# Routing by ranks, one bias product per bank, and a new order in every engine's queue of an adaLN RWKV and mixture-of-experts block

## The diff under test

Routing ranks the eight logits of a token by comparing all pairs (64 comparisons a token, ties broken by a matrix `edge` that is zero below the diagonal and 1.2e-38 from it on), instead of finding the largest, masking it and finding the largest again. Attention's bias is written to a whole bank of 512 columns by one product, both banks before the first token's product. The queues of TensorE, ScalarE and VectorE are put in a new order in all chunks; ScalarE changes its activation table four times a chunk in the middle chunks instead of twice. The memory operations of SyncE and GpSimd's queue are as before. The diff, cut to the start of the queues, ScalarE's loop, the bias and the routing:

```diff
             nc.scalar.preload_act_table_set(SILU_SET)
             tanh_r(c0, 0)
...
-            part_mix(c1, 2)
-            tanh_r(c0, 1)
+            add_bias(c1, 1)
             split_up(0)
-            add_bias(c1, 1)
+            split_up(1)
             state_falls(c1, 0)
-            add_bias(c1, 2)
-            add_bias(c1, 3)
             nc.scalar.preload_act_table_set(EXP_SET)
             state_exponentials(c1, 0)
+            add_bias(c1, 2)
             state_falls(c1, 1)
+            add_bias(c1, 3)
             output_falls(c1)
             state_exponentials(c1, 1)
-            split_up(1)
+            normalise2(c0)
             output_exponential(c1, 2)
-            output_exponential(c1, 3)
-            normalise2(c0)
-            normalise1(c2)
             affine2(c0, 0)
             affine2(c0, 1)
+            output_exponential(c1, 3)
+            normalise1(c2)
+            reciprocal_seed(c1)
             affine1(c2, 0)
-            reciprocal_seed(c1)
-            affine1(c2, 1)
             logits_out(c0)
             nc.scalar.preload_act_table_set(SILU_SET)
             tanh_r(c1, 0)
+            tanh_r(c1, 1)
             silu(c0, 0)
-            tanh_r(c1, 1)
+            affine1(c2, 1)
             part_mix(c2, 0)
             part_mix(c2, 1)
+            part_mix(c2, 2)
             silu(c0, 1)
...
             for n in range(2, 6):
                 affine1(nxt, 0)
                 nc.scalar.preload_act_table_set(SILU_SET)
                 tanh_r(cur, 0)
+                affine1(nxt, 1)
                 logits_out(prev)
-                affine1(nxt, 1)
+                part_mix(nxt, 0)
+                silu(prev, 0)
+                bias_top(cur)
                 tanh_r(cur, 1)
-                silu(prev, 0)
-                part_mix(nxt, 0)
+                silu(prev, 1)
                 part_mix(nxt, 1)
-                silu(prev, 1)
-                bias_top(cur)
-                part_mix(nxt, 2)
                 gap_out(prev)
                 add_bias(nxt, 0)
+                part_mix(nxt, 2)
                 add_bias(nxt, 1)
                 silu(prev, 2)
+                state_falls(nxt, 0)
+                nc.scalar.preload_act_table_set(EXP_SET)
+                state_exponentials(nxt, 0)
                 comb_out(prev)
-                state_falls(nxt, 0)
+                state_falls(nxt, 1)
+                nc.scalar.preload_act_table_set(SILU_SET)
                 silu(prev, 3)
+                output_falls(nxt)
                 silu(prev, 4)
                 nc.scalar.preload_act_table_set(EXP_SET)
-                state_exponentials(nxt, 0)
-                state_falls(nxt, 1)
+                state_exponentials(nxt, 1)
                 add_bias(nxt, 2)
-                output_falls(nxt)
-                state_exponentials(nxt, 1)
+                normalise2(cur)
                 add_bias(nxt, 3)
-                normalise2(cur)
                 output_exponential(nxt, 2)
                 output_exponential(nxt, 3)
...
                         pe.wait_ge(bias_done, c.batch + 1)
-                if c.n == 1:
-                    pe.wait_ge(x1_done, k + 1)
-                elif c.n:
-                    pe.wait_ge(x2_done, 2 * (c.n - 2) + k + 1)
+                    if c.n == 1:
+                        pe.wait_ge(x1_done, 2)
+                    elif c.n:
+                        pe.wait_ge(x2_done, 2 * (c.n - 1))
+                    for dst in yo:
+                        nc.tensor.matmul(dst[:, :], bias_pick[:, :], bias_hl[:, :].unsqueeze(1).to_broadcast([P, 2, H]),
+                                         start=True, stop=False, skip_group_check=True)
                 for t in (2 * k, 2 * k + 1):
-                    dst = yo[k][:, (t % 2) * H:(t % 2 + 1) * H]
-                    nc.tensor.matmul(dst, bias_pick[:, :], bias_hl[:, :], start=True, stop=False)
                     for kc in range(KH):
-                        last = nc.tensor.matmul(dst, rw[:, kc, t * P:(t + 1) * P], WoG[:, kc, :],
-                                                start=False, stop=(kc == KH - 1))
+                        last = nc.tensor.matmul(yo[k][:, (t % 2) * H:(t % 2 + 1) * H], rw[:, kc, t * P:(t + 1) * P],
+                                                WoG[:, kc, :], start=False, stop=(kc == KH - 1), skip_group_check=True)
                 last.then_inc(attn_mm, 1)
...
             modulate_norm1()
+            turn_square(V)
+            turn_columns()
+            turn_square(R)
+            turn_square(K)
             turn1(c0, 0)
             turn1(c0, 1)
-            turn_columns()
-            turn_square(K)
-            turn_square(V)
+            modulate_rest()
+            project(c0, (0,))
+            turn_gates()
+            project(c0, (1, 2, 3))
+            turn1(c1, 0)
+            project(c0, (4, 5))
             turn_gate_weight()
-            turn_square(R)
-            project(c0, (0, 1))
-            modulate_rest()
-            project(c0, (2, 3, 4))
-            turn1(c1, 0)
+            turn1(c1, 1)
             turn_square(O)
-            turn1(c1, 1)
-            project(c0, (5,))
-            turn_gates()
-            project(c1, (0, 1, 2, 3))
+            project(c1, (0, 1))
             attn(c0, 0)
             attn(c0, 1)
+            project(c1, (2, 3, 4))
             turn2(c0, 0)
             turn2(c0, 1)
-            project(c1, (4,))
             turn1(c2, 0)
+            logits(c0)
             project(c1, (5,))
             turn1(c2, 1)
-            logits(c0)
             up(c0, 0)
...
             def route(c, first, end):
-                lg, eq, pr, m1, l2, m2, w1m, w2m = (rt[:, j, :, :] for j in range(8))
-                v1, v2, gap, th, s, w1, w2 = (r1[:, j, :] for j in range(7))
+                lg, rank, first_is, sign, pr, even, turned = (rt[:, j, :, :] for j in range(7))
+                gap, th = r1[:, 2, :], r1[:, 3, :]
                 wide = lambda v: v.unsqueeze(2).to_broadcast([P, TT, E])
                 V = nc.vector
                 for n in range(first, end):
                         ins = V.tensor_reduce(lg, tp[:, 0:2 * TT * E].rearrange("p (t a e) -> p t e a", a=2, e=E),
                                               AX.X, ALU.add)
                     elif n == 1:
-                        ins = V.tensor_reduce(v1, lg, AX.X, ALU.max)
+                        ins = V.tensor_tensor(beats[:, :, :, :], lg.unsqueeze(2).to_broadcast([P, TT, E, E]),
+                                              lg.unsqueeze(3).to_broadcast([P, TT, E, E]), ALU.subtract)
                     elif n == 2:
-                        ins = V.tensor_tensor(eq, lg, wide(v1), ALU.is_equal)
+                        ins = V.tensor_tensor(beats[:, :, :, :], beats[:, :, :, :],
+                                              edge[:, :, :, :].to_broadcast([P, TT, E, E]), ALU.is_ge)
                     elif n == 3:
-                        ins = V.tensor_tensor(pr, eq, prio[:, :, :], ALU.mult)
+                        ins = V.tensor_reduce(rank, beats[:, :, :, :], AX.X, ALU.add)
                     elif n == 4:
-                        ins = V.tensor_reduce(s, pr, AX.X, ALU.max)
+                        ins = V.tensor_scalar(first_is, rank, 0.0, None, ALU.is_equal)
                     elif n == 5:
-                        ins = V.tensor_tensor(m1, prio[:, :, :], wide(s), ALU.is_equal)
+                        ins = V.scalar_tensor_tensor(out=sign, in0=rank, scalar=1.0, in1=first_is,
+                                                     op0=ALU.is_equal, op1=ALU.subtract)
                     elif n == 6:
-                        ins = V.scalar_tensor_tensor(out=l2, in0=m1, scalar=-3e38, in1=lg,
-                                                     op0=ALU.mult, op1=ALU.add)
+                        ins = V.tensor_tensor(pr, lg, sign, ALU.mult)
                     elif n == 7:
-                        ins = V.tensor_reduce(v2, l2, AX.X, ALU.max)
+                        V.tensor_reduce(gap, pr, AX.X, ALU.add).then_inc(gap_done, 1)
+                        ins = V.tensor_scalar(even, rank, 1.0, 0.5, ALU.is_le, ALU.mult)
                     elif n == 8:
-                        V.tensor_tensor(gap, v2, v1, ALU.subtract).then_inc(gap_done, 1)
-                        ins = V.tensor_tensor(eq, l2, wide(v2), ALU.is_equal)
+                        ve.wait_ge(gap_tanh, c.n + 1)
+                        ins = V.scalar_tensor_tensor(out=turned, in0=sign, scalar=0.5, in1=wide(th),
+                                                     op0=ALU.mult, op1=ALU.mult)
                     elif n == 9:
-                        ins = V.tensor_tensor(pr, eq, prio[:, :, :], ALU.mult)
+                        ins = V.tensor_tensor(pr, turned, even, ALU.add)
                     elif n == 10:
-                        ins = V.tensor_reduce(s, pr, AX.X, ALU.max)
-                    elif n == 11:
-                        ins = V.tensor_tensor(m2, prio[:, :, :], wide(s), ALU.is_equal)
```

(328 more changed lines are left out.)

70 lines of the change are left out of this document (35 added, 35 removed).

## What the kernel has to compute

```python
mod = (silu(c) @ wmod).reshape(4, 6, 1, 256)
sa, ca, ga, sb, cb, gb = (mod[:, i] for i in range(6))   # ga, gb: kept at least 0.25 away from zero
h = layernorm(x) * (1 + ca) + sa
# attention (RWKV): x_prev is h shifted by one step in time
xk, xv, xr = (x_prev + (h - x_prev) * m for m in (tmk, tmv, tmr))
k, v, r = xk @ Wk.T + bk, xv @ Wv.T + bv, xr @ Wr.T + br
wkv = wkv_scan(k, v, time_decay, time_first)             # running max and two running sums over 1024 steps
x = x + ga * ((sigmoid(r) * wkv) @ Wo.T + bo)
h = layernorm(x) * (1 + cb) + sb
# mixture of experts: 8 experts of 64, top 2, and a shared one of 128
logits = h @ gate_w.T
vals, idx = top_k(logits, 2)
comb = zeros.at[rows, idx].add(softmax(vals))
y = sum_e comb[:, e] * ((silu(h @ Wg[e]) * (h @ Wu[e])) @ Wd[e])
y = y + (silu(h @ sWg) * (h @ sWu)) @ sWd
out = x + gb * y
```

## The kernel as it stood

| | |
|---|---|
| time, median of three runs | 404.15 us |
| the profiled execution: its time, its span | 400.84 us, 399.0 us |
| PE busy, share of the span | 355.3 us, 89% |
| DVE (VectorE) busy | 339.9 us, 85% |
| ACT (ScalarE) busy | 269.0 us, 67% |
| POOL (GpSimd) busy | 50.0 us, 13% |
| chain that ended last, by engine | PE 58%, DVE 28%, issue 7%, POOL 3%, ACT 2% |
| mean granted clock of TensorE | 0.961 |

### Profiler output for the unedited kernel

How to read it: one execution, slowest core, us unless ns; L and a number is a source line. 1 busy time by engine, 2 the same in 40 slices (tenths; PEclk the granted TensorE clock), 3 DMA queues, 4 the chain that set the end, 5 groups by cost and what they waited for, 6 DMA issues and landing times.

```text
span 399.0 us, 4553 instructions
## 1 busy us (share of the span) xinstructions
PE 355.3 (89%) x1477; PEld 255.0 (64%) x1477; DVE 339.9 (85%) x682; ACT 269.0 (67%) x434; POOL 50.0 (13%) x74
## 2 busy tenths in 40 slices
PE   4793844499999999999999999999999999689886
PEld 4462332277677667758676867676877686567665
DVE  5589999479999999999999999999999899561551
ACT  2589894785699479954998399839993985142110
POOL 3100009100060022001300022002200110020000
PEclk9898886599999999999999999999999999999999
DMA  8911010000103000130011000500010000100002
GB/s 286 274 61 43 0 53 0 0 2 1 39 0 108 0 1 2 53 94 0 1 60 49 0 0 2 145 2 0 0 54 1 0 2 0 53 2 0 0 26 81
DMA packets 16240, 14.88 MB, mean 37 GB/s; under 512 B 4766, under 2 KB 15192, under 8 KB 16216
## 3 DMA queue, kind: packets, MB, share of 16 engines
q1 hardware_dynamic: 16184, 14.58, 12.3%
q10 hardware_dynamic: 32, 0.01, 0.0%
HBM read 10.38 MB, written 4.21 MB: 37 GB/s over the span
## 4 chain that ended last, share of the span: by engine, by line
PE 58%; DVE 28%; issue 7%; POOL 3%; ACT 2%; DMA 1%; SPq 0%; DVEq 0%; ACTq 0%; POOLq 0%
PE mm L861 20%; PE yo L892 13%; PE mm L764 11%; PE yo L789 6%; DVE mixed L1101 4%; PE tp L714 2%; DVE n_stats L1086 2%; DVE state L1119 2%; DVE state L1138 2%; POOL n_mr L343 1%; DVE pool_g L1276 1%; DVE pool_n L1179 1%; DVE ev L1135 1%; DVE state L1141 1%; PE cb L873 1%
## 5 line engine op out<-in xcount | busy, mean ns | idle before, releaser
L764 PE MATMUL mm<-mixed,WT 128*128 128x512 f32 x192 | 93.4, 626 | 9.1 <-DVE mixed L1101 8.2
L892 PE MATMUL yo<-WdG,act 128*128 128x256 f32 x320 | 71.6, 379 | 1.6 <-DVE act L1283 1.6
L892 PEld LDWEIGHTS yo<-WdG,act 128*128 128x128 f32 x320 | 60.2, 190 | 12.9 <-issue 3.1
L764 PEld LDWEIGHTS mm<-mixed,WT 128*128 128x128 f32 x192 | 37.6, 201 | 47.8 <-issue 35.1
L861 PE MATMUL mm<-h_h,w_up_h 128*128 128x512 f32 x160 | 54.4, 421 | 4.7 <-ACT pool_g L473 2.3
L861 PE MATMUL mm<-h_h,w_up_l 128*128 128x512 f32 x160 | 50.4, 396 | 0.0
L861 PE MATMUL mm<-h_l,w_up_h 128*128 128x512 f32 x160 | 50.3, 396 | 0.0
L473 ACT ACTIVATE pool_g<-mm 128x512 f32<-128x512 f32 x40 | 23.4, 586 | 31.4 <-PE mm L861 31.4
L335 POOL TENSOR_TENSOR n_ve<-n_mv,small 128x4 f32<-128x4 f32 x16 | 7.0, 437 | 298.0 <-DVE n_mv L1090 298.0
L861 PEld LDWEIGHTS mm<-h_h,w_up_h 128*128 128x128 f32 x160 | 28.0, 188 | 15.8 <-DVE pool_g L1276 5.2
L1101 DVE SCALAR_TENSOR_TENSOR mixed<-hT,cols,mixed 128x512 f32<-128x512 f32 x48 | 33.7, 743 | 1.5 <-ACT mixed L422 1.5
(11 more groups left out here) (160 smaller groups left out, 653.8 us busy)
## 6 DMA issues: line engine op xcount, KB each, us to landing
x_in<-in_L_attn_x_dram SPq DMA_DIRECT2D x8, 512.0 KB, 4.9
out_dram<-pool_x SPq DMA_DIRECT2D x5, 512.0 KB, 3.0
gate_rows<-gate_dram SPq DMA_DIRECT2D x4, 384.0 KB, 3.9
pool_x<-in_L_wmod_dram SPq DMA_DIRECT2D x2, 512.0 KB, 5.0
out_dram<-x_third SPq DMA_DIRECT2D x2, 512.0 KB, 2.9
pool_x<-in_L_wmod_dram SPq DMA_DIRECT2D x2, 256.0 KB, 3.9
pool_g<-in_L_ffn_Wg_dram SPq DMA_DIRECT2D x2, 256.0 KB, 5.2
pool_g<-in_L_ffn_Wu_dram SPq DMA_DIRECT2D x2, 256.0 KB, 4.6
```

The costliest lines, as they stand in the source:

```text
L764: last = nc.tensor.matmul(mm[PROJECT_BANK[j]][:, :], WT[:, w, kc, oc * P:(oc + 1) * P], mixed[:, w, kc, :], start=(kc == 0), stop=(kc == K ...
L892: last = nc.tensor.matmul(dst, act[:, e, t * P:(t + 1) * P], WdG[:, e, :], start=(e == 0), stop=(e == NB - 1))
```

## Forecast, written ahead of the run

The prediction took a cross-engine chain to bound the kernel before about 80 us, then TensorE to about 300 us, with VectorE almost as full. Sum: 404.2 - 5 (start) - 3.5 (routing) = 395.7 us, range 387 to 404.

## On the chip

The edit saved 2.6% of the run time.

After the change the kernel takes 392.25 us (median of four runs, 391.8 to 393.89) beside 403.15 us before (median of four, 401.83 to 404.42). The ratio is 0.9737, with a 95% interval from 0.9689 to 0.9786. The profiled executions have spans of 390.0 us and 399.0 us, so the traces hold 9.0 us of the gain.

A forecast was written before the change was run, and what follows sets the result against it.

The forecast's parts named there:

- The start: Around 70 to 80 us: chunk 0's normalise2 and affine2 ahead of chunk 2's normalisation win back 5 us.
- Routing: VectorE, each chunk: 13 small instructions instead of 20, net 0.6 us a chunk, 3.5 us over six chunks.
- The middle as a place of gain: Chunks where VectorE is full: shorter routing was to gain there, within the 3.5 us over six chunks.
- The end: After the last scan: no term of its own, only routing's 3.5 us where its chain is waited for.
- The bias: Attention's bias products: same number of columns, 32 of 256 become 16 of 512, so nothing counted.
- Twelve more table loads: ScalarE: loads of 1283 ns, 2.6 us a chunk, expected to be absorbed, ScalarE being busy 41.27 of 50 us.
- the slower case: Table loads between SiLU and exponentials delay TensorE; all 15.4 us showing gives 411 us; slower by over 0.5%: 0.16.

## Afterwards

### Why the prediction was right in its sum, and wrong in where it lies

The forecast was 395.7 us (387 to 404), faster by 8.5; measured were 392.25 us, faster by 10.9 against the runs of before on the same chips. The main cause of the outcome is the new order of the queues at the two ends of the kernel: in the traces the start gave 5.3 us and the end 5.4, and the middle took 1.7 back. The new operations in the old order gave nothing (ratio 1.0032, 0.9989 to 1.0075).

1. *The start (5 us expected, because chunk 0's second affine no longer stands behind chunk 2's normalisation, which waited 6.90 us for GpSimd): right in size, in part in cause.* Measured were 5.3 us, by the time at which TensorE turns chunk 1's routing weights (140.93 us before, 132.80 after, less 2.81 us of products that the new order puts behind this turn). With that normalisation alone put back ahead of the affine the kernel took 394.9 us and its span grew from 390.0 to 394.5 us, but 2.4 of these 4.5 us stood already where chunk 0's attention lands, ahead of the place that was changed. So the place is worth about 2 us at chunk 1's turn. The other 3 us belong to the rest of the start's new order, which was not tried part by part. The traces show what it did: GpSimd's instruction shrank from 5.51 to 0.29 us, with the old place too; and counted from the landing of chunk 0's attention, the step behind the second affine (h_l, the low part of chunk 0's normalised tokens) starts 4.6 us earlier with the rest of the new order and another 4.2 us earlier with the new place.

2. *Routing (0.6 us a chunk, 3.5 us in all, because VectorE is full in the middle): the size was about right, the reason was not.* In the new order the old routing costs 2.5 us over four chunks, 0.6 a chunk, and 3.7 us of span (4.5 us from the landing of chunk 0's attention on). In the old order the new routing and the new bias product give nothing. VectorE's 98% busy share was no proof that it bounds: before, TensorE was busy for 50.00 of 50 us in the same stretch, and no instruction of it waited for the routing. The new order turns the routing weights two up products (2.81 us) earlier, and only there do TensorE's products wait for a longer routing (1.8 us for comb).

3. *The middle as a place of gain: wrong.* It became 1.7 us longer. The step that failed is that no new wait was looked for when VectorE's queue was turned round: the product of the gate with the down weights now stands a few instructions ahead of the next chunk's statistics, while SyncE loads the gate rows, which wait for this product, ahead of that chunk's tokens. VectorE waits 1.5 us for the tokens of chunks 5 and 7. With the loads of tokens issued ahead of the gate rows the middle is 2.5 us shorter and the kernel takes 388.7 us.

4. *The end: missing from the sum.* It had no term beyond a share of the routing, and gave 5.4 us. With everything behind the last scan back in the old order, and the new routing kept, the end takes 5.2 us more and the kernel 398.68 us. What the order takes away are TensorE's waits for SiLU and gate products that stood behind routing steps, the copies of routing weights and divisions, 4.5 us before and none after. With the old routing in the new order the end grew by 0.2 us only, so its length is not the cause there. Putting back the order of chunk 7's expert stage alone cost 1.6 us of the 5.2, so most of the end's gain lies in chunk 6's.

5. *The bias (nothing expected): in agreement, but not tried alone.* In the chain that ended last the bias and the attention products of a chunk take four times 0.12 + 0.86 us before (3.92 us), and 0.46 + 3.45 us after (3.91 us).

6. *Twelve more table loads (absorbed, or 15.4 us in the slower case): absorbed for the most part, though not tried alone.* ScalarE is busy for 17.7 us more (286.7 beside 269.0), and TensorE waits for ScalarE in the middle for 1.8 us in all, for a normalisation and an affine, which it did not before. The Trainium skill gives 1283 ns for such a load (ScalarE: Activation LUTs, What ACT_TABLE_LOAD costs); the trace agrees, 1283 ns each.

That the sum came out is luck: two errors cancelled, 3.5 us counted as a gain, mostly in the middle, which lost 1.7, and 5.4 us at the end that were not counted. The 1.9 us between the medians' 10.9 and the spans' 9.0 lie in which executions were profiled: 400.84 us before, 2.3 under its median, and 391.8 after, 0.5 under its own.

### What to carry to other kernels

An operation made shorter pays only where its consumer's engine waits for it, and a reordering can make or unmake that wait: read the consumer's waits, not the producer's busy share. Look at the ramp at the start and the drain at the end separately from the full middle, since there one waiting instruction in an in-order queue holds up the other engines too: with the normalisation put back, ScalarE's 2.54 us of waiting for GpSimd stood ahead of 5.01 us of TensorE's idle time and 4.86 of VectorE's. Before a difference of spans is put down to a change, see whether it stands already ahead of the place that was changed: 2.4 of 4.5 us did in that trace. After moving work in one queue, check the DMA queue too: a transfer that waits for the moved instruction holds up those behind it.

### What the runs showed of the hardware that was not expected

A GpSimd instruction of 128x4 elements can be held up for as long as a run of VectorE's tensor_tensor instructions lasts. Before, n_mr started at 65.78 us and ended at 71.29. VectorE's timeline of before:

```profile
64.82 3.01 DVE L1322 TENSOR_TENSOR w_up_l<-pool_g,w_up_h 128x640 fp32r<-128x640 f32 x4
67.74 1.22 DVE L1150 TENSOR_TENSOR pool_n<-arg,state 128x1024 f32<-128x1024 f32 x1
68.88 1.22 DVE L1158 TENSOR_TENSOR pool_n<-arg,state 128x1024 f32<-128x1024 f32 x1
70.01 1.22 DVE L1154 TENSOR_TENSOR pool_n<-pool_n,arg 128x1024 f32<-128x1024 f32 x1
```

It ran without a gap until 71.23 us, and n_mr ended 0.06 us later. With the new operations in the old order n_mr took 5.51 us again, and again ended 0.06 us behind the last of these instructions (75.91 and 75.85 us). After the change it takes 0.29 us, beside the end of a scan of VectorE; the next GpSimd instruction (n_shift) starts beside a tensor_tensor of VectorE, takes 1.10 us and ends 0.06 us behind it (67.03 and 66.97 us). The Trainium skill (SBUF — State Buffer, section SBUF: two separate sides) says that VectorE instructions with two SBUF inputs and GpSimd's lock one pair of ports for a whole instruction. The ends 0.06 us behind VectorE's agree with that, though no run tried the ports by themselves, and the trace shows more: the wait lasted over several instructions of VectorE, until the queue paused.
